# Token stages of a convolution and routed feed-forward kernel: pooling matmuls one step later, a second PSUM home for turned images, DVE's stream transposes earlier, a variance step on POOL

## The diff under test

Five things move, and the arithmetic stays as it was. The pooling matmuls of a pair, the ACT chain after them and the last transpose of its result come one loop step later, so the loop has one more step. The second image of a pair is turned into PSUM banks 4 and 5, those of the logits, instead of waiting for banks 2 and 3 to be copied. DVE issues both stream transposes ahead of the maximum instead of between the statistics. ACT scales both images before it copies the turned ones, and both copies come before the exponential. The variance step moves from DVE to POOL, and POOL does both additions before both powers.

```diff
# the loop
-            for p in range(start, NP + 2):
+            for p in range(start, NP + 3):
# PE
+            psx = [pst, psm]
...
-                    wait_for(pe, tx_copied, 2 * q + b)
                     for k in range(8):
-                        last = pe.transpose(pst[:, k, :], slot(2 * q + b)[:, k * P:k * P + P], ident[:, :])
+                        last = pe.transpose(psx[b][:, k, :], slot(2 * q + b)[:, k * P:k * P + P], ident[:, :])
...
+                if later:                       # after the transposes of the logits
+                    wait_for(pe, mt_taken, p - 1)
+                    wait_for(pe, pl_done, p - 2)
+                    for k in range(8):
+                        for b in range(2):
+                            last = pe.matmul(psy[b * E:b * E + E, 0:P], mt[:, k, b * E:b * E + E],
+                                             x1t[(p - 2) % 3, b][:, k, :], start=(k == 0), stop=(k == 7))
+                    last.then_inc(pool_ready, 1)
                 if early:
                     wait_for(pe, mt_taken, p - 1)
                     turn_x1(p + 1, 0)
+                    wait_for(pe, ls_done, p + 1)
+                    turn_x1(p + 1, 1)
...
                 if early:
+                    wait_for(pe, tx_copied, 2 * p + 4)
                     logits(p + 1, 0)
                     logits(p + 1, 1)
-                if late:                        # pooling of the pair just turned, at the end of the step
-                    wait_for(pe, mt_taken, p)
...
# ACT
+                if first:
+                    scaled_y(p + 2, 0)
+                    scaled_y(p + 2, 1)
                 if early:
                     copy_x1(p + 1, 0)
+                    copy_x1(p + 1, 1)
                 if mid: ...                     # the exponentials
-                if early:
-                    copy_x1(p + 1, 1)
-                if first:
-                    scaled_y(p + 2, 0)
-                if first:
-                    scaled_y(p + 2, 1)
# DVE
+                if first:
+                    turn_y(p + 2, 0)
+                    turn_y(p + 2, 1)
                 if mid: ...                     # the maximum
                 if early:
                     stats(p + 1, 0)
-                if first:
-                    turn_y(p + 2, 0)
-                if early:
                     stats(p + 1, 1)
-                if first:
-                    turn_y(p + 2, 1)
...
# POOL
                     wait_for(pool, mt_taken, q - 2)
+                    wait_for(pool, tx_stats, 2 * q + b + 1)
+                    pool.tensor_scalar(var2[:, b, :], st2[b][:, :, 2], 1.0 / P, EPS_T,
+                                       ALU.mult, ALU.add).then_inc(v_ready, 1)
                     wait_for(pool, v_ready, 2 * q + b + 1)
...
+                if first:
+                    add(p + 2, 0)
+                    add(p + 2, 1)
                 if early:
                     rstd(p + 1, 0)
-                if first:
-                    add(p + 2, 0)
-                if early:
                     rstd(p + 1, 1)
-                if first:
-                    add(p + 2, 1)
```

More of the change, by code:

```diff
@@ L343, in run_phase2 @@
         def run_phase2(step, start):
-            for p in range(start, NP + 2):
-                step(p, first=p + 2 < NP, early=0 <= p + 1 < NP, mid=0 <= p < NP, late=1 <= p <= NP, last_=p >= 2)
+            for p in range(start, NP + 3):
+                step(p, first=p + 2 < NP, early=0 <= p + 1 < NP, mid=0 <= p < NP, late=1 <= p <= NP,
+                     later=2 <= p <= NP + 1, last_=3 <= p)
         @block.sync
@@ L527, in _, with step2 @@
             psm = banks(4, 2).rearrange("p (k m) -> p k m", k=8)
+            psx = [pst, psm]
             pslt = banks(6, 2)
-            def step2(p, first, early, mid, late, last_):
+            def step2(p, first, early, mid, late, later, last_):
                 def turn_x1(q, b):
                     wait_for(pe, x1_sum, 2 * q + b + 1)
-                    wait_for(pe, tx_copied, 2 * q + b)
                     for k in range(8):
-                        last = pe.transpose(pst[:, k, :], slot(2 * q + b)[:, k * P:k * P + P], ident[:, :])
+                        last = pe.transpose(psx[b][:, k, :], slot(2 * q + b)[:, k * P:k * P + P], ident[:, :])
                     last.then_inc(tx_ready, 1)
                 def logits(q, b):
-                    wait_for(pe, ls_done, q)
                     for k in range(8):
@@ L559, in step2 @@
                     turn_x1(p + 1, 0)
+                    wait_for(pe, ls_done, p + 1)
+                    turn_x1(p + 1, 1)
                 if last_:
-                    wait_for(pe, pl_done, p - 1)
-                    wait_for(pe, pt_taken, p - 2)
+                    wait_for(pe, pl_done, p - 2)
+                    wait_for(pe, pt_taken, p - 3)
                     pe.transpose(pspt, pl, ident[:, :]).then_inc(pt_ready, 1)
-                if early:
-                    turn_x1(p + 1, 1)
                 if late:
                     wait_for(pe, m_ready, p)
-                    wait_for(pe, tx_copied, 2 * p + 4 if early else 2 * NP)
+                    wait_for(pe, tx_copied, 2 * p + 3 if early else 2 * NP)
                     for k in range(8):
@@ L574, in step2 @@
                 if early:
+                    wait_for(pe, tx_copied, 2 * p + 4)
                     logits(p + 1, 0)
                     logits(p + 1, 1)
-                if late:
-                    wait_for(pe, mt_taken, p)
[L580 to L585, removed]
             run_phase2(step2, -2)
@@ L736, in _, with step2 @@
             psy = banks(0, 1)
-            pst = banks(2, 2)
+            psx = [banks(2, 2), banks(4, 2)]
             pslt = banks(6, 2)
-            def step2(p, first, early, mid, late, last_):
+            def step2(p, first, early, mid, late, later, last_):
                 def scaled_y(q, b):
@@ L751, in copy_x1 @@
                     wait_for(act, tx_stats, 2 * (q - 2))
-                    act.activation(x1t[q % 3, b].rearrange("p k c -> p (k c)"), pst, ACT.Copy).then_inc(tx_copied, 1)
+                    act.activation(x1t[q % 3, b].rearrange("p k c -> p (k c)"), psx[b], ACT.Copy).then_inc(tx_copied, 1)
+                if first:
+                    scaled_y(p + 2, 0)
+                    scaled_y(p + 2, 1)
                 if early:
                     copy_x1(p + 1, 0)
+                    copy_x1(p + 1, 1)
                 if mid:
@@ L762, in step2 @@
                     act.activation(ex8, mx8, ACT.Exp, bias=small[:, 1:2]).then_inc(e8_done, 1)
-                if early:
-                    copy_x1(p + 1, 1)
-                if first:
-                    scaled_y(p + 2, 0)
-                if first:
-                    scaled_y(p + 2, 1)
                 if last_:
-                    wait_for(act, pt_ready, p - 1)
-                    act.activation(pooled[:, :, 2 * (p - 2):2 * (p - 2) + 2].rearrange("p e b -> p b e"),
+                    wait_for(act, pt_ready, p - 2)
+                    act.activation(pooled[:, :, 2 * (p - 3):2 * (p - 3) + 2].rearrange("p e b -> p b e"),
                                    banks(1, 1)[:, 0:P].rearrange("p (b e) -> p b e", b=2), ACT.Copy).then_inc(pt_taken, 1)
[L773 to L778, removed]
+                if later:
+                    wait_for(act, pool_ready, p - 1)
+                    wait_for(act, inv_ready, p - 1)
+                    wait_for(act, pt_ready, p - 2)
+                    act.activation(pl_raw, psy[:, 0:P], ACT.Identity, scale=inv[:, p - 2:p - 1],
                                    accum_out=pl_sum[:, 0:1]).then_inc(pl_step, 1)
-                    wait_for(act, pl_step, 2 * p - 1)
+                    wait_for(act, pl_step, 2 * p - 3)
                     act.activation(pl_sum[:, 1:2], pl_sum[:, 0:1], ACT.Identity, scale=-1.0 / P).then_inc(pl_step, 1)
-                    wait_for(act, pl_step, 2 * p)
+                    wait_for(act, pl_step, 2 * p - 2)
                     act.activation(pl, pl_raw, ACT.Identity, bias=pl_sum[:, 1:2]).then_inc(pl_done, 1)
@@ L924, in stats @@
                     wait_for(dve, tx_copied, 2 * q + b + 1)
+                    wait_for(dve, r_ready, 2 * q + b - 1)
                     for k in range(0, 8, 2):
@@ L928, in stats @@
                     last.then_inc(tx_stats, 1)
[L930 to L933, removed]
                 if late:
@@ L977, in _ @@
             dve.wait_ge(y_act, STEPS // 2)
-            step2(-2, first=True, early=False, mid=False, late=False, last_=False)
+            step2(-2, first=True, early=False, mid=False, late=False, later=False, last_=False)
             dve.wait_ge(bn_sum, 1)
```

## The computation

```python
x = x + conv(layernorm_over_channels(x))        # conv: y[b,c,k,w] = sum_h x[b,c,h,w] P[c,k,h]; leaky ReLU, batch norm
t = to_tokens(x)                                # (256 images, 1024 tokens, 128 channels)
n = layernorm_over_channels(t)
logits = n @ gate_w.T + gate_b                  # 64 experts
probs = softmax(logits, axis=tokens)
topv, topi = top_k(probs over tokens, 8)        # for each image and expert
pooled = sum_k n[topi] * topv                   # for each image and expert, 128 channels
out = gelu(pooled @ weight1[e] + b1) @ weight2[e] + b2
t = t + scatter_add(topi, out * topv)
```

## Where the time went without the edit

| quantity | value |
|---|---|
| time, median of 3 runs | 1229.03 us (1228.34 to 1232.05) |
| the profiled execution | 1232.33 us, span 1230.6 us (core 5; the others 1215.0 to 1226.7) |
| busy over the span: PE, DVE, ACT, POOL | 659.2, 913.3, 765.4, 772.9 us |
| core 5, 920 to 950 us: PE, DVE, ACT, POOL busy | 19.31, 23.60, 13.82, 20.56 us of 30 |
| granted TensorE clock, core 5, 920 to 950 us | 0.89 |
| granted TensorE clock, core 5, 770 to 800 and 800 to 830 us | 0.63 and 0.77 |
| L926, one of 4 statistics instructions for an image (DVE) | 421 ns |
| L536, one of 8 transposes for an image (PE) | 277 ns |
| L752, copy of a turned image (ACT) | 1023 ns |
| L947, scaling of the logits (DVE) | 1212 ns |
| L970, scaling of the turned M (DVE) | 1180 ns |
| L554, one of 8 transposes of the logits (PE) | 315 ns |

### Profiler output for the unedited kernel

How to read it: one execution, slowest core, us unless ns; L and a number is a source line. 1 busy time by engine, 2 the same in 40 slices (tenths; PEclk the granted TensorE clock), 3 DMA queues, 4 the chain that set the end, 5 groups by cost and what they waited for, 6 DMA issues and landing times.

```text
span 1230.6 us, 49073 instructions; the slowest of 8 cores (1215.0 to 1230.6 us)
## 1 busy us (share of the span) xinstructions
PE 659.2 (54%) x19593; PEld 496.7 (40%) x19593; DVE 913.3 (74%) x2116; ACT 765.4 (62%) x1560; POOL 772.9 (63%) x1713
## 2 busy tenths in 40 slices
PE   0055555565555455545445664566666665666364
PEld 0044444343344334434334443565555553333121
DVE  4789999999999997898898964678887761111065
ACT  2489999999898897789788984344454431000010
POOL 3699999999998897788787942566666650000000
PEclk9998555555555555555555555678888887776698
DMA  8955457546654762643643500132333328787889
GB/s 213 320 220 210 162 187 256 186 154 237 212 192 153 264 191 100 247 174 134 242 174 140 192 4 19 53 111 96 119 111 109 108 78 275 258 280 246 258 292 357
DMA packets 70163, 225.64 MB, mean 183 GB/s; under 512 B 4080, under 2 KB 8304, under 8 KB 69808
## 3 DMA queue, kind: packets, MB, share of 16 engines
q1 hardware_dynamic: 63024, 204.68, 48.1%
q10 hardware_dynamic: 6912, 17.83, 4.1%
HBM read 196.28 MB, written 26.21 MB: 181 GB/s over the span
## 4 chain that ended last, share of the span: by engine, by line
PE 27%; issue 23%; POOL 20%; DVE 11%; DMA 9%; ACT 7%; SPq 1%; ACTq 1%; DVEq 0%; POOLq 0%
PE ps L494 15%; POOL arena_g L1043 15%; DMA arena_w<-weight 6%; ACT arena_g L712 3%; DVE arena_w L926 3%; DMA arena_g<-rest_tiles 3%; PE ps L583 2%; PE ps L554 2%; PE ps L651 2%; DVE ln_st L849 1%; PE ps L604 1%; ACT arena_w L752 1%; PE ps L536 1%; DVE arena_g L1009 1%; PE ps L607 1%
## 5 line engine op out<-in xcount | busy, mean ns | idle before, releaser
L494 PE MATMUL ps<-arena_g,arena_w 32*32 32x128 f32 x16384 | 377.9, 411 | 318.7 <-issue 254.6
L494 PEld LDWEIGHTS ps<-arena_g,arena_w 32*32 32x32 f32 x16384 | 291.0, 135 | 405.4 <-issue 377.8
L1043 POOL TENSOR_SCALAR arena_g<-arena_w,ln_r,ln_nmr 128x128 f32<-128x128 f32 x538 | 236.4, 460 | 7.5 <-POOL ln_nmr L1035 7.5
L878 DVE BATCH_NORM_STATS2 y_st<-arena_w 128x6 f32<-128x512 f32 x392 | 239.9, 670 | 0.2 <-issue 0.2
L1043 POOL TENSOR_SCALAR arena_g<-arena_g,ln_r,ln_nmr 128x128 f32<-128x128 f32 x538 | 237.3, 462 | 4.1 <-POOL ln_nmr L1035 3.6
L678 ACT ACTIVATE arena_w<-ps 128x2048 f32<-128x2048 f32 x112 | 185.1, 1653 | 59.6 <-PE ps L494 55.5
L849 DVE BATCH_NORM_STATS2 ln_st<-arena_w 128x6 f32<-128x256 f32 x512 | 169.7, 407 | 12.6 <-DMA arena_w<-rest_tiles 12.6
L849 DVE BATCH_NORM_STATS2 ln_st<-arena_g 128x6 f32<-128x256 f32 x512 | 169.6, 407 | 9.8 <-DMA arena_g<-rest_tiles 9.8
L712 ACT ACTIVATE arena_g<-arena_w,ln_nmr,ln_r 128x128 f32<-128x128 f32 x418 | 167.7, 485 | 8.9 <-POOL ln_nmr L1035 8.8
L712 ACT ACTIVATE arena_g<-arena_g,ln_nmr,ln_r 128x128 f32<-128x128 f32 x418 | 167.9, 486 | 8.3 <-POOL ln_nmr L1035 7.6
L1091 POOL TENSOR_TENSOR arena_g<-arena_g,arena_w 128x1024 f32<-128x1024 f32 x31 | 73.4, 2367 | 26.6 <-ACT arena_g L745 24.5
(11 more groups left out here) (130 smaller groups left out, 1044.5 us busy)
## 6 DMA issues: line engine op xcount, KB each, us to landing
arena_g<-rest_tiles SPq DMA_DIRECT2D x28, 2048.0 KB, 15.2
arena_w<-rest_tiles SPq DMA_DIRECT2D x27, 2048.0 KB, 8.7
arena_w<-weight SPq DMA_DIRECT2D x32, 1024.0 KB, 9.4
arena_w<-own_x SPq DMA_DIRECT2D x32, 512.0 KB, 5.0
out<-arena_g ACTq DMA_DIRECT2D x31, 512.0 KB, 10.7
arena_w<-own_tiles SPq DMA_DIRECT2D x4, 2048.0 KB, 8.7
arena_g<-own_tiles SPq DMA_DIRECT2D x4, 2048.0 KB, 12.0
m_scratch<-arena_w SPq DMA_DIRECT2D x16, 512.0 KB, 3.0
```

What stands on the lines that cost most here:

```text
L494: last = pe.matmul(half[S * j:S * j + S, w * 512 + b * COLS:w * 512 + (b + 1) * COLS], pw[rows, j * QUADS + q, :], z[g % 2][rows, :, :, (4 ...
L878: dve.bn_stats(y_st[g % 2][:, t, b, :, :].rearrange("p h t -> p (h t)"), src).then_inc(y_dve, 1)
L1043: last = pool.tensor_scalar(home(n)[:, k, :, :], raw(n)[:, k, :, :], ln_r[i][:, s:s + 1], ln_nmr[i][:, s:s + 1], ALU.mult, ALU.add)
```

## On the chip

Change in run time: -1.0%.

Over six runs each the kernel took 1219.43 us (1214.37 to 1221.12) after the change and 1230.79 us (1228.34 to 1239.11) before it. The ratio is 0.9897, with a 95% interval from 0.9864 to 0.9931: 11.4 us less by the medians. The profiled execution took 1214.37 us, with a span of 1212.8 us on core 3, the slowest; the others spanned 1205.4 to 1212.1 us.

The account below looks back on a forecast made before the run. It took a new loop round POOL, 14.05 us a step, as the bound, against about 13.3 for DVE alone. Saving 1.1 us over about 14 full steps gives 16, less perhaps 1 at the start: 1229 to 1214 us, range 1205 to 1224.

Parts of the forecast that it names:

- 16 us from the token stages: Token steps: 1.1 us less a step over about 14 full steps gives 16 us.
- the pooling one step later: PE in token steps: logits turned once scaled; pooling, two turnings and ACT's copies hide behind 2 stream transposes of 2.06 us.
- The hole's size: DVE before the maximum: largest hole, 1.3 us a step, while PE finishes pooling and then turns the logits.
- The lower clock of PE: Rival: PE's turnings, pooling and a copy in one loop at 1.2 GHz, near 16 us a step, about 1240; slower 0.05.
- The loop round POOL: From one scaling of the logits to the next, through stream transpose, ACT and POOL: 14.05 us, 1.1 less than before.
- hand-offs: Estimated term for hand-offs between engines in POOL's loop: 0.8 us a step.
- The ends: Start of token steps: additions ahead of first pair's powers cost perhaps 1 us; end: extra loop step adds no work.
- The stages it left alone: Expert and output stages: claimed to stay as they were.

## Afterwards

### Why the prediction had the right time and the wrong carrier

**The time.** 1214 us was forecast, with 1205 to 1224, and 1219.43 was measured. The direction was right. The sum behind it was not: it wanted 16 us from the token stages, less 1 at their start, and they gave 6.8. That the total came out inside the range is partly luck.

**What brings the gain.** The main cause is the order of DVE's work, with ACT's and POOL's fitted to it: the two stream transposes, 4.2 us that don't wait for the turned logits, now stand where DVE used to wait for PE to turn them. That wait fell from 2.2 us a step to nothing in the middle steps. With the new order and the pooling matmuls at their old place (the ACT chain behind them still one step later) the token stages took 246.6 us instead of 262.7, and the kernel 1208.38 us. The second image in the logits' banks and the variance on POOL, without the new order, left the token stages at 263.1 us. The order wasn't tried without those two parts, so what they add to it in company is only known for the variance: moved back to DVE it cost 2.6 us. Nor were the three engines' orders tried one by one: that DVE's carries the gain is read from its wait, and not shown by a run.

**What the pooling one step later does.** The prediction began with it: with the pooling later, the logits would be turned at once, and PE's pooling, two turnings and ACT's copies would hide behind the stream transposes. This is the step that failed. It had the pooling hold the turning back in every step. In the kernel before, the turning started 1.5 us behind the start of the scaling in 42 of 72 steps, as it does in all 72 after the change, and the mean was 1.8 us: the pooling held it back by 0.3 us a step, and the rest of DVE's wait was the turning itself. The prediction also counted what leaves the way to the turned logits and not what enters the way to the turned images, which now holds the pooling, 3.0 us in the short steps and 3.6 in the long ones. Put back to the end of the step, with all else kept, it makes the kernel faster than the change does, 1208.38 us (ratio to before 0.9827) against 1219.43 us (0.9897), and the token stages 9.3 us shorter; moved alone, it makes the kernel before slower by 45 us (1275.98 against 1231.06 us). With the new order the pooling is over in time even at the end of the step, as DVE then spends 2.4 us on the replacement and the scaling of the logits anyway: the turning starts 1.5 us behind the start of the scaling in all 72 steps there too.

**The hole's size.** The prediction put it at 1.3 us a step from the row of the maximum. Another 6.8 us over eight steps stood on the memset ahead of it, so it was 2.1 us.

**The lower clock of PE.** The prediction named a loop of PE at 1.2 GHz, near 16 us a step, as the strongest way to a slower kernel, and set it aside because the granted clock was 0.89. It came true in part, and it was true of the kernel before as well: 35 of its 72 middle steps were long, and in 17 of them the turning of the logits took 1.9 us or more. After the change, in the 20 long steps of 72, 15.44 us each, the turning of the logits and the pooling took 5.5 us together; in the 52 short ones, 14.20 us each, 4.5. The slow ones run at the lower level: the chain of waits has 1.94 us for eight turnings that take 1.08 at the higher, and the stretch of one such pooling, 834.88 to 838.50 us, has a granted clock of 0.50. With half of the pooling left out the long steps fell from 20 to 8. Two of the 20 had another cause, a small DVE subtraction that took 2.3 us instead of 0.16 while POOL was adding. An average of 0.89 or 0.86 over a stage says nothing about which matmuls get the lower clock.

**The loop round POOL.** It was put at 14.05 us and the common step is 14.2, and the traces bear the loop out for half of the steps. After the change, POOL goes round in 36 of the 72 steps without waiting for DVE's statistics, and these steps take 14.21 us on average, none over 14.4. In the other 36 it waits for them, 14.89 us on average, and all 20 long steps are among these. With the pooling back at the end of the step, POOL finds the statistics ready in 70 of 72. One term was missing: POOL's second addition waits 0.5 to 0.6 us a step for the load of the next input, which is issued behind the store of M; the prediction reads transfers nowhere. Its estimate of 0.8 us for hand-offs covered most of it by luck. Shortening the loop alone would bring little: with the two variance steps moved from POOL back to DVE the short steps took 14.6 us, and POOL waited 0.9 us in each step for DVE. Giving the loads another place among the stores wasn't tried.

**The ends.** The prediction expected about 1 us lost at the start and nothing at the end. The first scaling of logits came 1.6 us sooner. From the last one to the last scaled M it took 14.2 us instead of 12.2, as the pooling of the pair before now stands ahead of turning M. With the pooling back it took 12.8.

**The stages it left alone.** The expert stage was to stay and took 4.9 us less in the trace after, with the same instructions. About 2 us of that are the cut between the stages: the last scaling of M came 2.0 us later, while the first weights were already being loaded. The remaining 2.8 us, and 1.6 us less ahead of the first stream transpose (its start lies between 746.7 and 749.4 us in all eight traces, in no order that fits the changes), helped the time into the range although the token stages gave less than half of what was wanted. Their cause was not found. All eight traces separate, 148.7 to 150.9 us with the old order and 145.2 to 147.6 with the new, but the cores of a single trace lie up to 12 us apart, so chance is not ruled out.

### What to carry to other kernels

Before moving work off one chain, name the chain that it lands on, and how much room that one has: a move "one step later" puts the work in front of something else. A hole in an in-order engine is best filled with work of its own that is ready, as DVE did here with its stream transposes; the same matmuls cost 9.3 us more in one gap of PE than in another. When several parts are changed together, undo each: here the new order brought 16 us in the token stages together with the parts that bring nothing alone, and the later pooling took 9.3 back, which the total of 11 us hides. And before a step is called 15.2 us long, look at the single steps: that average hid steps of 14.5 and of 15.7 us with different limits.

### What the runs showed of the hardware

In these traces the lower clock falls mostly on the matmuls behind PE's longest idle stretch, so moving the idle stretch moves the cost. After the change PE waits 4.2 us before it turns the logits (33.2 us over eight steps), and a turning takes 377 ns a matmul there. With the pooling matmuls put back to the end of the step the longest wait stands before turning M, and in the costliest groups of core 6, 870 to 990 us, it is that one (L573) which is slow, and the turning of the logits (L554) less so:

```profile
L573 PE MATMUL ps<-ident,arena_w 128*128 128x128 f32 x72 | 14.2, 361 | 22.9 <-ACT arena_w L755 22.9
...
L554 PE MATMUL ps<-ident,arena_w 128*128 128x128 f32 x72 | 10.2, 289 | 13.1 <-DVE arena_w L944 13.1
```

The means over the eight cores in the middle steps say the same: 365 ns a matmul behind 3.4 us of waiting, and 278 ns behind 1.2. It is not always the first group: on core 3 of that kernel the turning of M behind a wait of 3.50 us took 1.06 us and only the logits after it were slow, with 3.40 us. The granted clock over 870 to 990 us was 0.86 after the change and 0.88 here, nearly the same. What differs is whether the slow matmuls are waited for. The Trainium skill, page "TensorE: Matmul & The Clock Gate", section "Part 1: The HAM clock gate (the "warmup" mystery)", says that the throttled state is the default and that activity releases it; the slow turnings behind the long waits agree.

Waits can stand on a tiny instruction ahead of the one that is really held up. The Trainium skill, page "Perfetto Trace Analysis", section "Tensor Engine Instruction (MATMUL, LD_WEIGHTS)", calls DVE's queue strictly first in, first out; the rows agree, as 6.8 us of waiting for PE stood before the 59 ns memset ahead of the maximum.

A tiny DVE instruction seems to be held by POOL; no run was made for it, but the traces are plain. In the four kernels with the new order, the subtraction on 128 numbers behind the maximum took 2.19 to 2.37 us in 58 of 512 cases, and each of these ended within 0.03 us of the end of one of POOL's large instructions; the others took 0.16 us, and all but one of them began while no such instruction ran. In the four traces with the old order it never happened. Nearly all of what DVE loses by it shows as busy time, and not as a wait.
